# First layer's routed experts on packed rows of 128, beside the rotary part

## The chip, the cores and the metric

One core of a Trainium2 chip runs the whole kernel. The metric is device microseconds of one execution. Engines are named as in the profile: PE (TensorE, products), PEld (its weight loads), DVE (VectorE), ACT (ScalarE), POOL (GpSimd) and SP (SyncE, which issues most DMAs here).

## The reference, cut to what matters

Eight sequences of 512 rows of 128 channels go through four steps, each with a layer norm before it, a layer norm behind it and a residual. Below, the steps are called a, b, c and d.

```python
x = x + norm(attn0(norm(x)))     # a: 16 heads, 4 key heads, rotary, causal
x = x + norm(ffn0(norm(x)))      # b: shared expert + 8 experts, top 2
x = x + norm(attn1(norm(x)))     # c: 16 heads of 8 channels
x = x + norm(ffn1(norm(x)))      # d: 4 experts, top 2
```

Step b gives every row the shared expert and the weighted sum of two of eight experts (128 to 512 channels, gelu, 512 to 128, with biases). The reference computes all eight for all rows and gives weight 0 to the six that a row did not choose:

```python
sel_w, sel_idx = top_k(softmax(xf @ router_w.T + router_b), 2)
sel_w = sel_w / sel_w.sum(-1, keepdims=True)
comb = zeros.at[arange(U)[:, None], sel_idx].set(sel_w)
for e in range(8):
    acc = acc + comb[:, e:e+1] * ffn(xf, w1[e], b1[e], w2[e], b2[e])
out = ffn(xf, shared...) + acc
```

Step d does the like with four experts and another gelu (erf in place of the tanh form), and its two weights are not normalised again.

## The kernel before, in words

Sequences are pipelined. One turn i (six equal ones, i from 1 to 6) does, in this order on PE:
- `phase_b(i)`: step b of sequence i beside the maxima of step c of sequence i-1. `interleave` (line 76) writes the order: the first experts' parts, three "stacks" (keys and queries of c spread out), then 16 times a "max" (four products whose result fills banks 0 to 3, `c_max_scores`, line 675) with expert parts between, then "split" and "turn" (the maxima become rows). `c_max` (line 1405) is DVE's reduction of those four banks; the next "max" waits for it. All nine experts (eight routed, one shared) are computed for all 512 rows: an "up" part is one product of 512 columns (line 760), a "down" part four products of 128 columns (line 768), four of each to an expert. DVE adds each expert's result, weighted, to `acc` (line 1517).
- `c_main(i-1)`: the attention of step c, 32 exponentials of 1024 columns on ACT (line 1114).
- `phase_a(i+1, "d", i-1)`: the rotary part of step a of sequence i+1 beside the first three experts of step d of sequence i-1. Five pairs of projections (lines 519, 525) are rotated by DVE (`a_rotate`, 1334), summed by POOL (390, 391), split into a high part by ACT (`a_high`, 1059) and a low part by DVE (`a_low`, 1343), written to DRAM by SP ("rotated", lines 343 and 345, 512 KB each) and fetched back in another layout (keys, lines 338 and 339; queries, line 355, four DMAs of 256 KB for each group of four heads).
- `a_main(i+1)`: 16 heads of step a, in steps of one head (`a_maxima`, `a_normalise`, transposes at line 578). The input norm of step c stands at DVE's steps 13 and 14.
- `bridge(i+1, i-1)`: output norm of a, the fourth expert of d, the projections of c, routing of b.

SP's order in the rotary part is fixed: for each p from 0 to 4 write high, write low, wait for both, fetch (`a_rope`, line 328). SP's DMAs share one queue (q1). After the sixth turn `phase_b(7)`, `c_main(6)` and `phase_end` (line 974) follow: step c of sequence 7 with step d of sequence 6 between its eight groups of scores ("quads"), then step d of sequence 7.

Of the kernel before, what the change touches and what calls it, by code (L numbers as in the profile page):

```python
# [22 lines left out]
NF = FF // P  # L23
EPS = 1e-5
# [18 lines left out]
QUADS = NB * H1 // GROUPS  # L43
SINGLES = 2 * NB * GROUPS
# [18 lines left out]
def beside_attention(k, n):  # L63

    pieces = expert_pieces(n)
    after = [p for p in pieces if k == "d" and p[1] == n - 1 and p[0] in ("up", "down")]
    return [p for p in pieces if p not in after], after

def put_off(k, b):

    return k == "b" and 1 <= b < NSEQ - 1

def interleave(k, b, n):

    pieces = expert_pieces(n)
    head, body, tail = pieces[:NF], pieces[NF:-2 * NB], pieces[-2 * NB:]  # L80
    order, used = list(head), 0
    for u, gap in enumerate((NF, NB - 1, 0)):
        order.append(("stack", u, 0))
        order += body[used:used + gap]
        used += gap
    while ("bias", 0, 0) not in body[:used]:
        order.append(body[used])
        used += 1
    order.append(body[used])
    rest, at = body[used + 1:], 0  # L90
# [5 lines left out]
    if put_off(k, b):  # L96
        tail = tail[:NB - 1]
    return order + [("split", 0, 0)] + tail[:NB // 2] + [("turn", 0, 0)] + tail[NB // 2:]

def sandwich_kernel(nc, io):
    with ExitStack() as ctx:
# [25 lines left out]
        def sem(name):  # L128
# [21 lines left out]
        euler = sb("euler", [P, NB * E0])  # L150
# [27 lines left out]
               nc.alloc_sbuf_tensor_at("hid1", [P, NF, T], F32, offset=r_p[0] + 16384)]  # L178
        rh = nc.alloc_sbuf_tensor_at("rh", [P, 2, T], F32, offset=r_p[0] + 16384)
# [23 lines left out]
        rm = sb("rm", [P, 4, NB])  # L203
        assert top[0] <= nc.sbuf_usable_end, (top[0], nc.sbuf_usable_end)
# [3 lines left out]
        rotated = nc.dram_tensor("rotated", [1 + NG, 2, P, 2, T], F32).ap()  # L208

# [12 lines left out]
        pch = {k: sem("pch_" + k) for k in ("ai", "ao", "bi", "bo", "ci", "co", "di", "do", "rope")}  # L222
# [18 lines left out]
        c_x3 = sem("c_x3"); c_zt = sem("c_zt"); c_att = sem("c_att")  # L241
# [5 lines left out]
        f_y = {k: sem("y_" + k) for k in "bd"}; f_acc = {k: sem("acc_" + k) for k in "bd"}  # L247
        d_rh_ps = sem("d_rh_ps"); d_rh = sem("d_rh")
# [15 lines left out]
        def s_bank(k, b):  # L264

            return 6 if ending(k, b) else SBANK

        def rh_bank(b, f):

            return 5 + f if ending("d", b) else RHBANK[f]  # L270
# [6 lines left out]

        def xt_bank(k, b):

            if ending(k, b):  # L280
                return 4
            if k == "a" or k == "c" and isinstance(b, int) and b == NSEQ - 1:
                return 5
            return YBANK if k == "c" else SBANK

        def xt_tile(k, b):

            if (k, b) == ("d", NSEQ - 1):
                return xta
            return xtb if k in ("c", "d") or isinstance(b, int) and b == 0 and k == "b" else xta  # L290

        def y_bank(k, b, e):
# [4 lines left out]
            if put_off(k, b):  # L297
                return VBANK if e == n - 1 else YBANK
# [22 lines left out]
        def _(sp):  # L321
# [5 lines left out]

            def a_rope(b):

                if not (isinstance(b, int) and b == 0):  # L330
                    sp.wait_ge(res_done["a"], b)
                    sp.dma_start(x0[:], x_dram[b]).then_inc(a_in, 16)
                def keys(heads, landed):
                    for r in range(4):
                        src = rotated[0, r // 2, :, r % 2, :].rearrange("(h j) t -> j h t", j=HALF)[:, heads, :]
                        rows = slice(HALF * r, HALF * r + HALF)
                        swapped = slice(HALF * ((r + 2) % 4), HALF * ((r + 2) % 4) + HALF)
                        sp.dma_start(ks1[rows, heads, :].bitcast(F32), src).then_inc(landed, 16)
                        sp.dma_start(ks2[swapped, heads, :].bitcast(F32), src).then_inc(landed, 16)

                for p in range(1 + NG):
                    sp.wait_ge(a_hi, 5 * b + p + 1)
                    sp.dma_start(rotated[p, 0], hi[:, p % 2].bitcast(F32)).then_inc(a_scr, 16)
                    sp.wait_ge(a_lo, 5 * b + p + 1)
                    sp.dma_start(rotated[p, 1], lo[:, p % 2].bitcast(F32)).then_inc(a_scr, 16)
                    if p == 2:
                        keys(slice(1, KV0), a_kst)
                    sp.wait_ge(a_scr, 160 * b + 32 * p + 32)
                    if p == 0:
                        keys(slice(0, 1), a_kst0)  # L350
                        continue
                    for r in range(4):
                        src = rotated[p, r // 2, :, r % 2, :].rearrange("(h j) t -> j h t", j=HALF)
                        rows = slice(HALF * r, HALF * r + HALF)
# [6 lines left out]
            for i in range(1, NSEQ - 1):  # L361
                a_rope(i + 1)
# [1406 lines left out]
```

## Time and profile before

| what | us |
|---|---|
| median of 3 runs (2009.95 to 2020.33) | 2018.03 |
| the profiled execution's own time | 2018.14 |
| its span, first to last instruction | 2016.1 |
| PE busy in it | 1900.6 (94%) |
| DVE busy | 1296.3 (64%) |
| ACT busy | 1136.3 (56%) |
| POOL busy | 269.6 (13%) |
| mean granted clock of PE | 0.976 |

The page gives busy time by engine, the span in slices, the DMA queues, and the costliest groups of instructions. A busy share is a mean over stretches with different limits. A turn of this kernel has five stretches that can be cut out by times (us from the start of the span), and a row for a stretch gives each engine's busy time in it, PE's granted clock (1.00 is 2.4 GHz, 0.50 is 1.2 GHz) and the DMA engines' share. A row of a timeline is: start, duration until the group's end, engine, line, operation, output and input, count, and in brackets the idle time before it and who ended it.

### The profile page before, as it was taken

The numbers are of one execution on the slowest core, as the hardware profiler recorded it, in microseconds if no ns is written. First come the engines' busy times: TensorE is split into PE (matmuls) and PEld (weight loads), VectorE is DVE, ScalarE is ACT, GpSimd is POOL, SyncE is SP. The second block draws the span as 40 slices with busy tenths as digits, with TensorE's granted clock in tenths as the row PEclk, the third lists the DMA queues.
The fourth block names the chain that finished last, engine by engine and source line by source line (L and its number), as shares of the span: only waits on it lengthen the run. The fifth ranks groups of instructions, "written<-read, shape, count | busy, mean of one in ns | idle before, by whom it ended". The sixth has DMA issues, their size and how long they took to land.

```text
span 2016.1 us, 32037 instructions
## 1 busy us (share of the span) xinstructions
PE 1900.6 (94%) x12232; PEld 1207.0 (60%) x12232; DVE 1296.3 (64%) x3123; ACT 1136.3 (56%) x2145; POOL 269.6 (13%) x401
## 2 busy tenths in 40 slices
PE   4989989999999999999999999999999999997997
PEld 2757756467664676647765477646766467663535
DVE  4872867388573885658765676737867388573633
ACT  2844753748537674466646575474753758437452
POOL 4030010040101301021010401004010030101001
PEclk7999999999999999999999999999999999999879
DMA  5716000052000710007000260004300062000000
GB/s 172 250 61 176 1 6 1 1 157 74 11 1 1 207 24 11 1 25 206 1 12 1 70 162 7 6 1 130 101 12 1 1 173 58 6 1 1 1 1 11
DMA packets 45938, 107.95 MB, mean 54 GB/s; under 512 B 7117, under 2 KB 8154, under 8 KB 45274
## 3 DMA queue, kind: packets, MB, share of 16 engines
q1 hardware_dynamic: 45114, 103.81, 18.1%
q8 instruction: 97, 1.59, 0.3%
q0 software_dynamic: 672, 2.10, 0.3%
q14 instruction: 55, 0.45, 0.1%
HBM read 61.85 MB, written 44.04 MB: 53 GB/s over the span
## 4 chain that ended last, share of the span: by engine, by line
PE 72%; DVE 16%; ACT 6%; issue 4%; POOL 1%; DMA 1%; DVEq 0%; POOLq 0%; ACTq 0%
PE ps L768 17%; PE ps L760 16%; PE ps L578 7%; PE ps L587 6%; PE ps L728 3%; PE ps L563 3%; ACT pt L1114 3%; PE ps L597 3%; PE ps L564 3%; DVE pb L1363 2%; PE ps L685 2%; DVE nm L1354 2%; PE ps L709 2%; DVE prods L1340 2%; DVE acc L1517 1%
## 5 line engine op out<-in xcount | busy, mean ns | idle before, releaser
L1126 ACT ACTIVATE hid<-ps,f0b 128x512 f32<-128x512 f32 x288 | 196.3, 688 | 307.1 <-PE ps L760 287.5
L1074 ACT ACTIVATE pb<-ps,nm 128x128 f32<-128x128 f32 (+3 forms) x512 | 268.3, 531 | 128.2 <-DVE nm L1354 127.6
L768 PEld LDWEIGHTS ps<-f0w,hid 128*128 128x128 f32 x2304 | 271.8, 192 | 41.3 <-issue 38.6
L1408 DVE TENSOR_REDUCE nm<-ps 128x4 f32<-128x2048 f32 x112 | 256.4, 2290 | 62.3 <-PE ps L685 62.3
L768 PE MATMUL ps<-f0w,hid 128*128 128x128 f32 x2304 | 289.6, 279 | 0.0
L1354 DVE TENSOR_REDUCE nm<-ps 128x1 f32<-128x128 f32 (+3 forms) x512 | 233.4, 485 | 58.4 <-PE ps L564 57.7
L760 PE MATMUL ps<-xta,f0w 128*128 128x512 f32 x504 | 239.3, 606 | 2.2 <-ACT xta L1051 2.2
L378 POOL TENSOR_SCALAR rstd<-mv 128x2 f32<-128x2 f32 x128 | 27.8, 217 | 1565.9 <-DVE mv L1293 1563.4
L1114 ACT ACTIVATE pt<-ps 128x1024 f32<-128x1024 f32 x224 | 210.0, 1024 | 11.7 <-PE ps L713 11.2
L1517 DVE SCALAR_TENSOR_TENSOR acc<-ps,comb,acc 128x128 f32<-128x128 f32 x416 | 116.8, 343 | 124.9 <-PE ps L768 124.5
L563 PE MATMUL ps<-ks,qs 128*128 128x128 f32 (+3 forms) x512 | 181.7, 368 | 0.0
L578 PE MATMUL ps<-ident,pb 128*128 128x128 f32 x1280 | 168.2, 279 | 6.7 <-DVE pb L1363 6.6
L564 PE MATMUL ps<-ks,qs 128*128 128x128 f32 (+3 forms) x512 | 166.4, 325 | 0.0
L1363 DVE TENSOR_SCALAR pb<-pb,rsum 128x128 f32<-128x128 f32 (+3 forms) x512 | 163.2, 383 | 4.5
L578 PEld LDWEIGHTS ps<-ident,pb 128*128 128x128 f32 x1280 | 140.1, 142 | 40.5 <-DVE pb L1363 31.4
L587 PE MATMUL ps<-ptt,v 128*64 128x512 f32 (+3 forms) x1024 | 164.3, 444 | 0.0
L1126 ACT ACTIVATE hid<-ps,f1b 128x512 f32<-128x512 f32 x128 | 87.2, 687 | 118.2 <-PE ps L760 104.7
L760 PEld LDWEIGHTS ps<-xta,f0w 128*128 128x128 f32 x504 | 87.8, 190 | 91.5 <-issue 80.9
L728 PE MATMUL ps<-pt,vs 128*9 128x512 f32 x896 | 117.1, 595 | 15.6 <-ACT pt L1114 10.7
L768 PEld LDWEIGHTS ps<-f1w,hid 128*128 128x128 f32 x1024 | 118.9, 192 | 15.5 <-issue 8.8
L1421 DVE COPY zt<-ps 128x512 f32<-128x512 f32 x28 | 19.4, 692 | 165.8 <-PE ps L728 165.8
L768 PE MATMUL ps<-f1w,hid 128*128 128x128 f32 x1024 | 122.5, 277 | 3.7 <-ACT hid L1126 2.8
(178 smaller groups left out, 2792.2 us busy)
## 6 DMA issues: line engine op xcount, KB each, us to landing
qs<-rotated SPq DMA_DIRECT2D x128, 256.0 KB, 5.0
rotated<-hi SPq DMA_DIRECT2D x40, 512.0 KB, 4.2
rotated<-lo SPq DMA_DIRECT2D x40, 512.0 KB, 4.1
ks<-rotated SPq DMA_DIRECT2D x64, 192.0 KB, 6.0
f0w<-f0w SPq DMA_DIRECT2D x2, 2304.0 KB
ks<-rotated SPq DMA_DIRECT2D x64, 64.0 KB, 2.0
x<-x SPq DMA_DIRECT2D x9, 256.0 KB, 2.7
f1w<-f1w SPq DMA_DIRECT2D x2, 1024.0 KB
```

The costliest lines, as they stand in the source:

```text
L563: pe.matmul(s, q, ks1[:, h // 4, 0:n], start=False, stop=False, skip_group_check=True)
L564: pe.matmul(s, q, ks2[:, h // 4, 0:n], start=False, stop=True, skip_group_check=True).then_inc(a_s, 1)
L578: last = pe.transpose(ps[:, bank, col:col + P], pb[:, h % 2, SEG[i] + P * kb:SEG[i] + P * kb + P], ident[:])
L587: last = pe.matmul(ps[64 * s:64 * s + 64, 7, P * kb:T], v0[:, kb, D0 * kv:D0 * kv + D0], ptt[:, (2 * j + s) % 3, TSEG[kb]:TSEG[kb] + n], s ...
L760: pe.matmul(ps[:, up_bank(k, b, u), :], g["w1"][:, e, m * P:m * P + P], xt_tile(k, b)[:], start=True, stop=True).then_inc(f_h[k], 1)
L768: last = pe.matmul(ps[:, y_bank(k, b, e), m * P:m * P + P], hid[e % 2][:, f, m * P:m * P + P], g["w2"][:, e, f, :], start=(f == 0), stop=( ...
L1074: act.activation(pb[:, h % 2, SEG[i]:SEG[i] + n], ps[:, u % 4, 0:n], ACT.Exp, bias=nm[:, u % 8:u % 8 + 1], accum_out=sums[:, h % 2, i:i + ...
L1114: act.activation(pt1[:, w % 4], ps[:, bank:bank + 2, :], ACT.Exp, scale=SC1).then_inc(c_exp, 1)
L1126: act.activation(hid[e % 2][:, m, :], ps[:, up_bank(k, b, u), :], ACT.Gelu_apprx_tanh if k == "b" else ACT.Gelu, bias=g["b1"][:, e, m:m + ...
L1354: dve.tensor_reduce(nm[:, u % 8:u % 8 + 1], ps[:, u % 4, 0:P * (u % NB + 1)], AX_X, ALU.max, negate=True).then_inc(a_nm, 1)
L1363: last = dve.tensor_scalar(seg, seg, rsum[:, h % 2, i:i + 1], None, ALU.mult)
L1408: dve.tensor_reduce(nm1[:, i, :, hq], ps[:, 0:GROUPS, :], AX_X, ALU.max, negate=True).then_inc(c_nm, 1)
```

## The change

For sequences 1 to 7, step b's eight routed experts no longer run on all 512 rows. Each row is copied, once for each of its two experts, into a slot of 15 blocks of 128 rows. Blocks 0 to 7 belong to experts 0 to 7; seven extra blocks take the rows of experts with more than 128. The extra blocks' experts are known at run time only, so that their weights are fetched from DRAM at an address from a register. Sequence 0 keeps the nine dense experts.

The steps, by engine:
- In `phase_b(i)` PE adds up, by products with a triangle and with ones, each row's rank in its experts (`ranks_of`); POOL works out the slots in some 40 small instructions (`dispatch`) and scatters the rows to DRAM with eight indirect DMAs. SP reads the extra experts' numbers into registers, fetches their biases, the first two experts' weights and the packed rows (`dispatched`).
- In `phase_a(i+1)`, beside the rotary part, PE runs the 15 blocks: transposes in groups of four, per block four up products and four down products, all of 128 columns. DVE copies the results pair by pair (`block_out`), SP writes them to DRAM (`give_back`) and fetches the further extra experts' weights into two alternating buffers (`expert_of`). These buffers lie over the queries of heads 8 to 15, so that the fetches of those two groups come after all blocks.
- POOL gathers each row's two results with eight indirect DMAs (`gather`); DVE adds them to the shared expert's result (`combine`) and does b's output norm, all in steps 9 to 11 of `a_main`.
- The shared expert's up part comes at the end of the maxima, its down part, with the bias product, in the rotary part.
- Step d of sequence i-1: its router stays in the rotary part, its first expert moves to the bridge, the three others to the next turn's maxima.
- At the end: seventh sequence's blocks alone (`last_blocks`), then three experts of d, then the projections, stacks and score groups of c of sequence 7.

Nothing is done on the host, and the reference's computation is unchanged.

```diff
-def interleave(k, b, n):
+def block_of(n):
+    g, q = n // 4, n % 4
+    return (2 * g + q, None) if q < 2 else (E0 + 2 * g + q - 2, 2 * g + q - 2)
+def second_stage(d):
...
+        ups = {e: [("up", e, f) for f in range(NF)] for e in range(E1)}
+        downs = {e: [("down", e, t) for t in range(NB)] for e in range(E1)}
+        order += [("weights", "d", 0)] + ups[1][:2] + [("stack", 0, 0), ("bias", "d", 0)] + ups[1][2:]
+        order += [("rank", 0, 0), ("stack", 1, 0)] + downs[1] + [("stack", 2, 0), ("weights", "b", 0)] + ups[2]
+        rest = downs[2] + ups[3] + downs[3]
+    at = 0
     for v in range(QUADS):
         order.append(("max", v, 0))
         while at < len(rest) * (v + 1) // QUADS:
             order.append(rest[at])
             at += 1
...
+    return order + [("split", 0, 0)] + [("shared", 0, f) for f in range(NF)] + [("turn", 0, 0)]
```

SP:

```diff
+            def expert_of(i, j, e):
+                if j >= 2:
+                    sp.wait_ge(k_y, BLOCKS * (i - 1) + 4 * (j // 2 - 1) + 3 + j % 2)
+                sp.dma_start(w1x[j % 2][:], io["f0w1"][:, bass.ds(e, 1), :]...).then_inc(s_wx[j % 2], 16)
+                sp.dma_start(w2x[j % 2][:], io["f0w2"][:, bass.ds(e, 1), :, :]...).then_inc(s_wx[j % 2], 16)
+            def give_back(i, m):
+                sp.wait_ge(k_ev, PAIRS * (i - 1) + m + 1)
...
+            def rest_of_blocks(i, experts):
+                for m in range(2, PAIRS):
+                    if m < EXTRA - 2:
+                        expert_of(i, m + 2, experts[m + 2])
+                    give_back(i, m)
+            def beside_blocks(b, i, experts):
+                put(b, 0)
+                fetch(b, 0)
+                put(b, 1)
+                fetch(b, 1)
+                put(b, 2)
+                keys(slice(1, KV0), a_kst)
+                fetch(b, 2)
+                expert_of(i, 2, experts[2])
+                put(b, 3)
+                give_back(i, 0)
+                expert_of(i, 3, experts[3])
+                give_back(i, 1)
+                put(b, 4)
+                rest_of_blocks(i, experts)
+                for n in range(4):
+                    sp.wait_ge(s_back[n], 32 * i)
+                fetch(b, 3)
+                fetch(b, 4)
```

PE:

```diff
+            def block_up(i, n):
+                row, j = block_of(n)
...
+                if j is not None:
+                    pe.wait_ge(s_wx[j % 2], 32 * ((4 - j % 2) * (i - 1) + j // 2 + 1))
+                for f in range(NF):
+                    w = f0w1[:, row, f * P:f * P + P] if j is None else w1x[j % 2][:, f * P:f * P + P]
+                    last = pe.matmul(ps[:, 4 + n % 2, f * P:f * P + P], w, xbt[:, n // 4 % 2, n % 4 * P:n % 4 * P + P],
+                                     start=True, stop=True)
+                last.then_inc(k_h, 1)
+            def blocks_from(i, first, end):
+                for n in range(first, end):
+                    block_down(i, n)
+                    if n + 2 < BLOCKS:
+                        if n % 4 == 0 and n + 4 < BLOCKS:
+                            block_turn(i, n // 4 + 1)
+                        block_up(i, n + 2)
+            def phase_a(a, d, i):
+                a_second(a, 0)
+                pe.wait_ge(c_att, d + 1)
+                a_pair(a, 1)
+                a_pair(a, 2)
+                pe.wait_ge(a_v, 2 * a + 2)
+                shared_and_router(i, d, a)
+                a_pair(a, 3)
+                pe.wait_ge(a_prod, 5 * a + 3)
+                block_turn(i, 0)
+                d_logits(d)
+                block_up(i, 0)
+                block_up(i, 1)
+                a_pair(a, NG)
+                blocks_from(i, 0, BLOCKS - 2)
+                a_scores(a, 0)
+                blocks_from(i, BLOCKS - 2, BLOCKS)
+                a_main(a, "x", i)
```

ACT (`blocks_with` is a gelu of four times 128 columns for each block) and DVE:

```diff
+                a_high(a, 1)
+                blocks_with(i, 1, 3)
+                a_high(a, 2)
+                blocks_with(i, 3, 5)
+                a_high(a, 3)
+                blocks_with(i, 5, 7)
+                a_high(a, 4)
+                blocks_with(i, 7, BLOCKS)
...
+                routing_weights("d", d)
+                a_rotate(a, NG)
+                block_out(i, 0)
+                a_low(a, 2)
+                block_out(i, 1)
+                block_out(i, 2)
+                a_low(a, 3)
+                block_out(i, 3)
+                a_low(a, 4)
+                for m in range(4, PAIRS - 1):
+                    block_out(i, m)
+                a_maxima(a, 0, range(NB))
+                a_normalise(a, 0)
+                block_out(i, PAIRS - 1)
...
+                    if blocks is not None and s == H0 // 2 + 1:
+                        combine(blocks)
+                    if blocks is not None and s == H0 // 2 + 2:
+                        b_out_stats(blocks)
+                    if blocks is not None and s == H0 // 2 + 3:
+                        b_out_scale(blocks)
```

POOL, after the rotary sums of the turn:

```diff
+            def gather(i):
+                for n in range(4):
+                    pool.wait_ge(s_back[n], 32 * i)
+                pool.wait_ge(a_scr, 160 * min(i + 2, NSEQ))
+                for c in range(2):
+                    for t in range(NB):
+                        pool.indirect_dma_start(yg[:, c, t, :], None, back, bass.IndirectOffsetOnAxis(places[:, c, t:t + 1], 0),
+                                                bounds_check=BLOCKS * P - 1).then_inc(s_yg, 16)
```

## Rows read from the trace of the kernel before

**Rows 1.** The page, part 1: busy time of each engine and share of the span.

```profile
PE 1900.6 (94%) x12232; PEld 1207.0 (60%) x12232; DVE 1296.3 (64%) x3123; ACT 1136.3 (56%) x2145; POOL 269.6 (13%) x401
```

**Rows 2.** Windows of turn 3: length, busy by engine, PE clock, DMA share, GB/s.

```profile
791.41:842.44 51.03, 50.74 (x300) 33.22 (x299) 40.35 (x39) 16.50 (x24) 0.00 (x0) 1.00 0.00 1
842.44:850.44 8.00, 8.00 (x52) 5.60 (x52) 3.75 (x7) 4.88 (x8) 0.00 (x0) 1.00 0.00 0
850.44:880.49 30.05, 27.91 (x252) 7.93 (x248) 5.48 (x19) 29.96 (x33) 1.85 (x4) 1.00 0.01 1
880.49:932.61 52.12, 49.54 (x265) 33.47 (x265) 40.59 (x99) 22.06 (x36) 20.86 (x23) 0.97 0.48 136
932.61:1004.57 71.96, 70.38 (x522) 51.76 (x521) 54.91 (x160) 52.85 (x146) 1.94 (x4) 1.00 0.23 64
sum 241.19, PE 233.89 PEld 149.28 DVE 161.64 ACT 141.65 POOL 32.45; mean PE 33.41 PEld 21.33 DVE 23.09 ACT 20.24 POOL 4.64
```

**Rows 3.** DVE by line, 791.1 to 845.7: busy, mean ns, idle before.

```profile
L1408 DVE TENSOR_REDUCE nm<-ps 128x4 f32<-128x2048 f32 x16 | 36.6, 2290 | 8.9 <-PE ps L685 8.9
L1517 DVE SCALAR_TENSOR_TENSOR acc<-ps,comb,acc 128x128 f32<-128x128 f32 x28 | 7.8, 342 | 2.1 <-PE ps L768 2.1
```

**Rows 4.** PE's timeline: a score group, an expert's up, an expert's down part.

```profile
794.98 0.50 PE L685 MATMUL ps<-kst,qst 32*128 32x512 f32 x4 [0.29 <-DVE nm L1408]
...
842.88 3.70 PE L760 MATMUL ps<-xta,f0w 128*128 128x512 f32 x8
...
922.22 3.73 PE L768 MATMUL ps<-f1w,hid 128*128 128x128 f32 x32
```

**Rows 5.** SP's timeline: the second query group's fetch, the write behind it.

```profile
924.22 1.85 SPq L355 DMA_DIRECT2D qs<-rotated  x4
926.12 0.43 SPq L343 DMA_DIRECT2D rotated<-hi  x1
```

**Rows 6.** Landings: a write issued at 899.5, then those issued 926 to 927.

```profile
rotated<-hi SPq DMA_DIRECT2D x1, 512.0 KB, 2.6
...
rotated<-hi SPq DMA_DIRECT2D x1, 512.0 KB, 10.7
rotated<-lo SPq DMA_DIRECT2D x1, 512.0 KB, 11.7
qs<-rotated SPq DMA_DIRECT2D x1, 256.0 KB, 10.2
```

**Rows 7.** PE's timeline after a pause; windows with the clock at half.

```profile
906.54 1.34 PE L519 MATMUL ps<-xta,wqa 128*128 128x512 f32 x2 [1.88 <-DVE prods L1341]
...
1859.50:1869.70 10.20, 7.54 (x21) 3.06 (x21) 3.50 (x5) 5.36 (x9) 0.93 (x3) 0.51 0.00 0
...
1903.70:1941.00 37.30, 35.46 (x156) 10.81 (x156) 19.93 (x34) 16.23 (x17) 0.00 (x0) 0.50 0.00 1
```

**Rows 8.** ACT's timeline, an exponential of 128 columns; DVE's subtraction, all calls.

```profile
928.49 0.37 ACT L1074 ACTIVATE pb<-ps,nm 128x128 f32<-128x128 f32 x1 [2.53 <-DVE nm L1354]
...
L1348 DVE TENSOR_TENSOR lo<-oab,hi 128x1024 fp32r<-128x1024 f32 x40 | 51.4, 1285 | 22.7 <-ACT hi L1064 22.5
```

**Rows 9.** PE's timeline, transposes of heads 11 to 14: one start a step.

```profile
978.22 1.31 PE L578 MATMUL ps<-ident,pb 128*128 128x128 f32 x10
982.32 1.31 PE L578 MATMUL ps<-ident,pb 128*128 128x128 f32 x10
986.50 1.31 PE L578 MATMUL ps<-ident,pb 128*128 128x128 f32 x10
991.11 1.31 PE L578 MATMUL ps<-ident,pb 128*128 128x128 f32 x10 [0.40 <-DVE pb L1363]
```

**Rows 10.** The groups by line: POOL's DMAs of the output.

```profile
L403 POOL DMA_DIRECT2D out<-x x8 | 5.0, 620 | 15.9 <-DVE x L1329 15.9
```

**Rows 11.** PE's timeline near the end: last projections of c; rows of maxima.

```profile
1851.34 1.02 PE L643 MATMUL ps<-xtb,w1q 128*128 128x512 f32 x2
...
1899.58 0.60 PE L922 MATMUL ps<-ident,nmw 128*128 128x128 f32 x4
```

More of the change, by code:

```diff
@@ L23 @@
 NF = FF // P
+DISPATCH = 26
+PREPARED = 3 + E0
 EPS = 1e-5
@@ L60, in expert_pieces @@
     return order
[L63 to L73, printed above, removed]
-def interleave(k, b, n):
[L79 to L90, printed above, removed]
+def block_of(n):
+    g, q = n // 4, n % 4
+    return (2 * g + q, None) if q < 2 else (E0 + 2 * g + q - 2, 2 * g + q - 2)
+def second_stage(d):
+    order = []
+    if d is None:
+        order += [("stack", 0, 0), ("rank", 0, 0), ("stack", 1, 0), ("stack", 2, 0), ("weights", "b", 0)]
+        rest = []
+    else:
+        ups = {e: [("up", e, f) for f in range(NF)] for e in range(E1)}
[4 more added lines that the diff above has]
+    at = 0
     for v in range(QUADS):
@@ L346, in a_rope @@
                     if p == 2:
                         keys(slice(1, KV0), a_kst)
[L348 to L354, printed above, removed]
-                        sp.dma_start(qs[rows, 4 * (p - 1):4 * p, :].bitcast(F32), src).then_inc(a_qst[p - 1], 16)
+                    fetch(b, p)
@@ new lines, in block_down @@
+            def block_down(i, n):
+                row, j = block_of(n)
+                pe.wait_ge(k_g, BLOCKS * (i - 1) + n + 1)
+                if n >= 4 and n % 2 == 0:
+                    pe.wait_ge(k_ev, PAIRS * (i - 1) + n // 2 - 1)
+                for f in range(NF):
+                    last = pe.matmul(ps[:, 6 + n // 2 % 2, n % 2 * P:n % 2 * P + P], hidb[:, n % 4, f, :],
+                                     f0w2[:, row, f, :] if j is None else w2x[j % 2][:, f, :],
+                                     start=(f == 0), stop=(f == NF - 1))
+                last.then_inc(k_y, 1)
@@ L865, in bridge @@
             def bridge(a, d):
-                after = beside_attention("d", E1)[1] if d is not None else []
-                for what, e, m in after[:NF]:
-                    piece("d", d, what, e, m)
+                if d is not None:
+                    for m in range(NF):
+                        piece("d", d, "up", 0, m)
                 to_channels("c", a - 1)
-                for what, e, m in after[NF:]:
-                    piece("d", d, what, e, m)
+                if d is not None:
+                    for m in range(NB):
+                        piece("d", d, "down", 0, m)
@@ L1016, in phase_end @@
                 pe.wait_ge(c_exp, 32 * c + 32)
-                pieces_of(ups[13:16])
-                pieces_of(downs[12:16])
+                for m in range(1, NF):
+                    piece("d", d, "up", E1 - 1, m)
+                pieces_of("down", E1 - 1)
             pe.wait_ge(s_ident, 16)
```

864 lines of the change are left out of this document (566 added, 298 removed).

## The prediction

> **What bounds the kernel now.** I read the page first, for the engines' shares: PE is busy 94% of the span, DVE 64% [rows 1]. Alone that says: take work off PE. So I then cut one turn (of six equal ones, 241.2 us each) into its stretches [rows 2] and looked in each for the second-busiest engine. The reader is to see three things. Maxima stretch (51.0 us): PE 50.7, but DVE 40.4, and the same window by DVE line has 16 reductions of 2.29 us plus 28 short sums [rows 3]; PE's timeline there shows the next group of scores starting the moment a reduction ends, with PE idle before it [rows 4]. DVE is hardly behind PE. Rotary stretch (52.1 us): PE 49.5, DVE 40.6, and the only one in which DMA is heavily used. SP's timeline shows its order there, and the landings show a queue: a 512 KB write that takes 2.6 us with nothing ahead takes 10.7 and 11.7 us when issued behind key and query fetches [rows 5, 6]. Attention of the last layer (30.05 us): ACT 29.96, untouched by the change.
>
> **The change, part by part.** The sum is made against the profiled execution: 2018.14 us, span 2016.1 and 2.0 around it. The median of the three runs is 2018.03, so the two are one number here.
>
> *PE work.* One dense expert is 3.70 us up and 3.73 us down [rows 4]. Eight go, 59 us a turn. Fifteen packed blocks come: 4 up and 4 down products of 128 columns each; 16 such take 3.73 us (two instructions each), so 0.233 and, with its hand-over, about 0.245 us each: 1.96 us a block, 29.4 us, plus four groups of transposes at about 0.55. PE is relieved of some 28 us a turn. The steps below ask where that goes.
>
> *Maxima stretch (first score group to first exponential, 59.0 us now).* Left on PE are three last-layer experts and the shared up part. DVE keeps 16 x 2.29 = 36.6 us, and the score group (0.50 us) needs the banks that the reduction reads, so a step cannot be under 2.29 + 0.50 + some 0.08 = 2.87 us. Fifteen steps and two sums that stick out by about 0.6 us: 44.3 against 51.0, a gain of 6.7. The tail (four shared up products, turn, exponential table now loaded after the row copy) is some 7.1 for 8.0. If PE's clock falls, with PE now half idle, the score group costs 1.0 us and the gain is gone. I take 5 of 0 to 8 us, as the clock is 1.00 in the maxima now [rows 2] but was half where PE worked in short bursts [rows 7]. The head before it (routing, two expert parts, stacks) is as long as now: one up and one down part fewer, but ranks and a second weight transpose more, 16.6 us each; nothing.
>
> *Rotary stretch: nominal.* The shared part's bias products add 1.15 us. The fifth rotary pair starts at 906.54 now, after a PE wait of 1.88 [rows 7]; transposes, logits and two up parts take the place of the last-layer parts ahead of it and of that wait, so that the first block's down product can start at about 908.2. From there PE needs 28 parts of 0.98 and three transposes, 29.1 us, then the first scores (1.6) and a softmax before the first transposes (about 2.5 that nothing covers): 941.1 for 932.6, so +8.5 us were nothing late. ACT has 60 activations of 128 columns: one takes 0.37 us [rows 8], 22 us in all beside PE's 29; not the bound.
>
> *Rotary stretch: the weights.* Seven blocks need an expert that a register picks, 512 KB each. Two are loaded in the stretch before. The third is issued on SP behind everything up to the fetch of the second query group, and the last part of that fetch, issued at about 925.6, now lands 10.2 us later, at 935.8 [rows 5, 6]. The queue ahead was already full in the kernel before, so moving the low part of the third rotation earlier by some 3 us does not help. The third expert then lands where the two halves of the write behind that fetch land now: 926.12 + 10.7 = 936.8 and some 1.5 us after. PE wants it for block 6, at 908.2 + 9 x 0.98 + 1.1 = 918.1: a wait of **19 us**. Queued behind this wait on PE is the down part of block 5; DVE's copy of that pair stands ahead of the low part of the fourth rotation; SP waits for this before it issues the fourth expert. So: 937.1 + up and down part at half clock 3.9, copy 0.5 (an estimate, from 256 of the 2048 columns that take 2.29), subtraction 1.3 [rows 8], issues 1.3, landing 3.5 (2.6 and what is ahead) = 947.6, a second wait of 6 to 7 us at block 7. The fifth expert hangs in the same way on block 7 and the fifth rotation: about 4 us at block 10. The sixth is there; the seventh costs about 0.5. With the parts that remain the first transposes stand at 977: +44.6, and with the clock up throughout +40.2. I take **+42**; if only the first wait stays, +29.
>
> *The clock's place in this.* After the pause of 1.88 us two products of 512 columns took 1.34 us, where two of the eight in 3.70 take 0.93 [rows 4, 7]; where PE worked 7.5 of 10.2 us in short bursts, the granted clock was 0.51, which is the lower of its two levels [rows 7]. The Trainium skill, page "TensorE: Matmul & The Clock Gate", section "HAM oscillation — how this bites in real kernels", says that small row counts which wait by DMA for the next weights start each piece cold. By that rule every one of the four waits is paid for a second time; by the rows alone only the long ones are. My 42 stays; by the page the term would be an estimated 45.
>
> *First-layer attention heads (72.0 us).* The combine, the output norm and its scaling move into steps 9 to 11 of DVE. A step is 4.10 us, and the input norm that already stands there stretched two of them to 4.18 and 4.61 [rows 9], 0.6 us for twelve instructions. The output norm is as long; the eight sums are 7.8 / 28 x 8 = 2.2 us [rows 3]. Between 1 (as the norm) and 5 (nothing absorbed) I take 3. The gathers are hidden: the blocks' rows are back at about 980, step 9 is at 1010. Their price on POOL is not in the trace; a plain POOL transfer holds it 0.62 us [rows 10], so eight are 5 us or more, and they hurt from 3.7 us apiece.
>
> *Scatter and slot arithmetic* (POOL, some 40 small instructions and 8 scatters): hidden under maxima and attention, 80 us; if that cover were gone, the blocks' first transposes would wait. Rank products, mask sum and row loads: under 1 us, beside other work.
>
> *Sum of a turn:* +42 + 3 - 5 = **+40**, six times 240. The first turn has no last-layer experts in its head: -8.
>
> *The end.* The seventh sequence's blocks have no rotary part beside them. From 1851.34 to 1899.58 the kernel now does projections, stacks and eight score groups with the sixth sequence's experts between [rows 11]. Afterwards this is a line: the attention before ends 12 us earlier (1837.6), 20.5 us to the first block, 30 of blocks with weights nearly in time on an empty queue, 20.5 to the second expert's sum, on which the combine is queued in DVE, 12 of combine and norms, 11.5 of projections and stacks, 25 of score groups at 3.1, 1.5 of split: 1959.7 for 1899.6, **+60** (50 to 75).
>
> Total: 2018.1 + 240 - 8 + 60 = **2310 us**.
>
> **The rivals.**
> - *Weights in time.* If the expert loads do not stand behind the rotary traffic, a turn is +8.5 + 3 - 5 = +6.5, and the time 2018 + 39 - 8 + 60 = 2109. For it: 512 KB with nothing ahead land in 2.6 us [rows 6]. The Trainium skill, page "DMA: Bandwidth & Descriptors", section "Queues, rings and completion order", says completion is "not FIFO per issuing engine", which is the door to this case. Against it: each landing of this stretch comes in order of issue, and a write that came after the fetch landed after it [rows 6]. The same section says that each engine consumes its ring in order, and the trace agrees. Chance 0.17.
> - *PE's work decides (faster).* Place: the maxima stretch. If the reductions overlapped so that only PE's 18 us of scores and parts counted, it would fall by 32 us, a turn would be -20, and with 35 at the end for 60 the time 1925. It decides if a step can be under 2 us; against it, 2.29 us in every one of 16 rows and PE idle at the hand-over [rows 3, 4]. Chance 0.06.
> - *Clock and gathers.* The clock stays at half through the maxima (no gain there, +5) and each gather takes 5 us or more, so that DVE waits at step 9 (some +11): 2310 + 96 = 2406. For it: 37 us at 0.50 late in the kernel, with PE hardly idle [rows 7]. Chance 0.11.
>
> **How the numbers follow.** My forecast has 0.62: the turn between +21 (one wait, full gain of 8) and +54 gives 2190 to 2405 with the end's bounds. With the chances above and 0.04 for something near the present time, the range of 8 in 10 leaves out the faster case, the same, most of the weights-in-time case and the upper tail: 2120 to 2405. A measurement of this kernel can tell 0.5%, 10 us. Faster by more than that 0.06, within it 0.03, slower 0.91.
>
> **What would show it.** Right: two long PE waits a turn before up parts on the picked weights, released by their DMA, about 19 and 6 us; a granted clock of half behind them; score groups 2.9 us apart in the maxima with PE idle; SP's third expert load issued after the second query fetch. Wrong: blocks that run through at 2 us each; score groups closer than 2.8 us; a turn under 245 us. The forecast falls if the rotary stretch stays under 65 us.

## The result, and the profile after

Before 2013.99 us, after 2368.71 us (medians of four runs each, 2006.78 to 2020.33 and 2367.18 to 2369.80): 1.176 times as long, with a 95% interval of 1.172 to 1.181. The profiled execution took 2369.8 us, its span is 2368.0. The forecast was slower, 2310 us, in a range of 2120 to 2405.

PE's busy time, in the first part of the page, hardly fell although eight dense experts a turn went, as the mean granted clock fell from 0.976 to 0.846; its share is down from 94% to 79% [rows 1]:

```profile
PE 1881.8 (79%) x11819; PEld 1239.5 (52%) x11819; DVE 1258.9 (53%) x2990; ACT 1133.3 (48%) x2386; POOL 435.3 (18%) x778
```

Turn 3 by stretch, columns as in [rows 2]: maxima, tail, attention of the last layer, rotary part, heads.

```profile
880.44:928.50 48.06, 34.05 (x129) 18.82 (x128) 35.33 (x19) 4.92 (x7) 8.53 (x11) 0.53 0.19 54
928.50:938.83 10.33, 9.50 (x36) 5.34 (x36) 6.91 (x21) 4.38 (x6) 2.54 (x5) 0.70 0.04 13
938.83:970.14 31.31, 28.12 (x242) 7.25 (x240) 4.36 (x15) 30.07 (x34) 1.84 (x4) 0.95 0.02 6
970.14:1067.40 97.26, 65.18 (x396) 54.81 (x395) 35.28 (x79) 33.98 (x88) 19.12 (x19) 0.81 0.45 134
1067.40:1143.07 75.67, 71.46 (x520) 53.11 (x521) 59.66 (x181) 53.38 (x146) 13.54 (x27) 0.98 0.17 37
```

Against [rows 2] the rotary stretch has 45.1 us more, and nothing comes back for it: maxima and tail together take 58.4 for 59.0, with the clock at 0.53 in the maxima where it was 1.00. Attention has 1.3 more, the heads 3.7.

PE's timeline in the rotary stretch, the rows of the first down part and of the up parts with a wait ahead of them (in brackets: the wait, and what ended it). Four times PE stands before an up part on picked weights. Loads ended the three long waits, and the part behind them takes 2.04 us for 1.06; ACT ended the fourth, of 0.36 us:

```profile
1001.13 1.05 PE L1067 MATMUL ps<-f0w,hidb 128*128 128x128 f32 x8
...
1027.09 2.04 PE L1056 MATMUL ps<-xbt,w1x 128*128 128x128 f32 x8 [16.89 <-DMA w2x<-f0w]
...
1037.58 2.05 PE L1056 MATMUL ps<-xbt,w1x 128*128 128x128 f32 x8 [6.94 <-DMA w2x<-f0w]
...
1049.32 2.05 PE L1056 MATMUL ps<-xbt,w1x 128*128 128x128 f32 x8 [4.41 <-DMA w2x<-f0w]
...
1059.38 1.13 PE L1056 MATMUL ps<-xbt,w1x 128*128 128x128 f32 x8 [0.36 <-ACT hidb L1497]
```

SP's timeline beside it: the third expert (L415, L416) is issued behind the fetch of the second query group; the next low part only after the first long wait; the fourth expert behind that:

```profile
1013.96 1.73 SPq L396 DMA_DIRECT2D qs<-rotated  x4
1015.89 0.36 SPq L415 DMA_DIRECT2D w1x<-f0w  x1
1016.35 0.38 SPq L416 DMA_DIRECT2D w2x<-f0w  x1
...
1032.26 0.33 SPq L385 DMA_DIRECT2D rotated<-lo  x1
...
1033.25 0.69 SPq L415 DMA_DIRECT2D w1x<-f0w  x1
```

The landings of the two issues at 1015.9 and 1016.4 (KB each, us from issue to landing), where [rows 6] has 2.6 for 512 KB with nothing ahead:

```profile
w1x<-f0w SPq DMA_DIRECT2D x1, 256.0 KB, 10.0
w2x<-f0w SPq DMA_DIRECT2D x1, 256.0 KB, 10.6
```

DVE's timeline in the maxima: a step is 3.20 us, 2.29 of reduction and 0.91 of waiting for a score group, which now takes 0.80 on PE for the 0.50 of [rows 4]:

```profile
884.46 2.29 DVE L1791 TENSOR_REDUCE nm<-ps 128x4 f32<-128x2048 f32 x1 [0.91 <-PE ps L892]
887.66 2.29 DVE L1791 TENSOR_REDUCE nm<-ps 128x4 f32<-128x2048 f32 x1 [0.91 <-PE ps L892]
```

The end, in windows: to the first block, the blocks, the experts of d and the combine, projections to the first rows of maxima, the rest. Before, the first four of these were one window of 51.98 us (in the second fence, with the rest after it).

```profile
2127.90:2152.59 24.69, 18.30 (x93) 13.06 (x93) 8.51 (x30) 5.03 (x6) 3.71 (x8) 0.79 0.00 0
2152.59:2186.50 33.91, 30.99 (x254) 30.07 (x254) 5.93 (x24) 19.87 (x64) 2.91 (x1) 0.95 0.35 102
2186.50:2216.68 30.18, 23.70 (x135) 15.97 (x133) 10.84 (x42) 8.97 (x14) 11.67 (x16) 0.97 0.09 25
2216.68:2258.48 41.80, 15.99 (x65) 7.25 (x65) 21.58 (x17) 7.94 (x13) 0.29 (x1) 0.54 0.00 0
2258.48:2368.00 109.52, 93.16 (x552) 48.35 (x552) 46.94 (x134) 50.61 (x60) 11.61 (x19) 0.87 0.02 6
```

```profile
1847.60:1899.58 51.98, 43.37 (x241) 26.49 (x242) 33.09 (x66) 19.77 (x30) 7.13 (x10) 0.90 0.00 1
1899.58:2016.10 116.52, 100.97 (x554) 49.31 (x552) 48.08 (x138) 50.70 (x60) 11.58 (x19) 0.80 0.02 5
```

Before, the score groups of the end had the last experts' parts between them. Now they stand alone (PE busy 16.0 of 41.8 us), and blocks, experts and projections stand in a line ahead of them.

### The profile page after: what moved, and what is told of

It is laid out like the page before. It is cut to its first block, busy times and chain, and to the rows that moved or that the text cites. A ratio compares the mean times of both kernels' runs of the same rounds, so it can differ in the third digit from the quotient of the medians.

```text
span 2368.0 us, 32510 instructions
## 1 busy us (share of the span) xinstructions
PE 1881.8 (79%) x11819; PEld 1239.5 (52%) x11819; DVE 1258.9 (53%) x2990; ACT 1133.3 (48%) x2386; POOL 435.3 (18%) x778
## 4 chain that ended last, share of the span: by engine, by line
PE 53%; DVE 24%; DMA 8%; ACT 6%; issue 5%; SPq 2%; POOL 1%; DVEq 0%; POOLq 0%; ACTq 0%
DVE nm L1791 10%; DMA w2x<-f0w 5%; PE ps L962 5%; PE ps L785 5%; PE ps L972 5%; PE ps L794 4%; PE ps L1056 4%; PE ps L892 4%; DMA rotated<-lo 3%; DVE pb L1740 3%; PE ps L932 3%; DVE nm L1731 3%; ACT pt L1429 3%; PE ps L1067 3%; PE ps L804 2%
## 5 line engine op out<-in xcount | busy, mean ns | idle before, releaser
L1056 PE MATMUL ps<-xbt,w1x 128*128 128x128 f32 x392 | 74.0, 349 | 183.2 <-DMA w2x<-f0w 181.4
L1934 DVE COPY yb<-ps 128x256 f32<-128x256 f32 (+1 forms) x56 | 22.7, 406 | 348.5 <-PE ps L1067 348.5
L785 PE MATMUL ps<-ident,pb 128*128 128x128 f32 x1280 | 171.6, 282 | 27.5 <-DVE pb L1740 23.7
L892 PE MATMUL ps<-kst,qst 32*128 32x512 f32 x448 | 86.7, 765 | 122.8 <-DVE nm L1791 122.0
L972 PE MATMUL ps<-f1w,hid 128*128 128x128 f32 x1024 | 173.9, 336 | 4.1 <-ACT hid L1439 2.8
L972 PEld LDWEIGHTS ps<-f1w,hid 128*128 128x128 f32 x1024 | 156.9, 240 | 31.6 <-issue 21.1
L1497 ACT ACTIVATE hidb<-ps,b1x 128x128 f32<-128x128 f32 x196 | 56.1, 372 | 234.4 <-PE ps L1056 234.4
L1056 PEld LDWEIGHTS ps<-xbt,w1x 128*128 128x128 f32 x392 | 66.1, 255 | 188.7 <-issue 182.1
L932 PE MATMUL ps<-pt,vs 128*9 128x512 f32 x896 | 124.4, 628 | 16.4 <-ACT pt L1429 11.3
L593 POOL DMA_INDIRECT yg<-back,places x56 | 58.7, 1049 | 425.8 <-DMA back<-yb 410.0
L892 PEld LDWEIGHTS ps<-kst,qst 32*128 32x128 f32 x448 | 31.8, 274 | 196.3 <-DVE nm L1791 190.6
```

The costliest lines, as they stand in the source:

```text
L785: last = pe.transpose(ps[:, bank, col:col + P], pb[:, h % 2, SEG[i] + P * kb:SEG[i] + P * kb + P], ident[:])
L892: last = pe.matmul(ps[:, g, :], qst[rows, hq, i * P:i * P + P], kst[rows, hq, :], start=True, stop=True)
L932: last = pe.matmul(ps[32 * g:32 * g + D1 + 1, 6 + hg % 2, :], vs[:, kb, 4 * hg + g, :], pt1[:, (2 * y + g // 2) % 4, g % 2, :], start=(kb ...
L972: last = pe.matmul(ps[:, y_bank(k, b, e), m * P:m * P + P], hid_of(k, b, e)[:, f, m * P:m * P + P], g["w2"][:, e, f, :], start=(f == 0), s ...
L1056: last = pe.matmul(ps[:, 4 + n % 2, f * P:f * P + P], w, xbt[:, n // 4 % 2, n % 4 * P:n % 4 * P + P], start=True, stop=True)
```

## The experiments

Two questions were put: what are the 45 us of the rotary stretch, and where did the 5 us of the maxima go? All times are medians of four runs; the kernel before was 2012.5 (first four) and 2012.2 us (the others) beside them. "Rotary" is turn 3's stretch. Turns differ: over the six turns of each profiled execution, from the last exponential to the first transposes, its mean is 51.7 us before, 98.1 after, 69.7 in e1, 87.1 in e2, 80.0 in e3, 72.1 in e2b, 72.3 in e6 (68.8 to 75.0) and 70.6 in e7. "Idle" is PE's idle time ahead of the up parts on picked weights over the whole run, from the groups by line.

| kernel | us | ratio to before (95%) | rotary | idle |
|---|---|---|---|---|
| after | 2368.7 | 1.176 (1.172 to 1.181) | 97.3 | 183.2 |
| e1 | 2189.3 | 1.086 (1.082 to 1.091) | 70.6 | - |
| e2 | 2295.9 | 1.141 (1.136 to 1.145) | 86.7 | 123.3 |
| e3 | 2257.0 | 1.121 (1.116 to 1.126) | 79.2 | 79.9 |
| e2b | 2213.1 | 1.100 (1.095 to 1.104) | 72.1 | 55.0 |
| e6 | 2201.0 | 1.092 (1.088 to 1.096) | 72.5 | 48.4 |
| e4 | 2355.5 | 1.170 (1.165 to 1.175) | 97.6 | |
| e5 | 2338.1 | 1.160 (1.155 to 1.165) | 97.8 | |
| e7 | 2166.5 | 1.076 (1.072 to 1.080) | 67.7 | |
| e8 (one run) | 2360.0 | | 98.0 | |

**e1: weights that are there.**

```diff
-                    w = f0w1[:, row, ...] if j is None else w1x[j % 2][...]
+                    w = f0w1[:, row % E0, ...]
-                    pe.wait_ge(s_wx[j % 2], 32 * ((4 - j % 2) * (i - 1) + j // 2 + 1))
```

(the down part likewise; `expert_of` issues nothing)

> The seven extra blocks use expert weights that already lie in SBUF (row of a fixed expert instead of the picked one), so the loads of the picked experts and PE's waits for them are left out; all products stay. Theory (late weights): the rotary stretch falls from 97.3 us to 60 to 64 (nominal 60.6), with no PE wait before an up part; a turn about 35 us shorter, total 2155 us (2140 to 2175). Rival (the blocks' own cost: many short products, half clock): the rotary stretch stays above 80 us and the total above 2265.

Measured 2189.3 us and 70.6 for the rotary stretch: between the two. The loads and what hangs on them are worth 26.7 us a turn, not the 33.5 that the forecast put between nominal and late. PE's and ACT's timeline show what was under them:

```profile
956.30 2.07 PE L1062 MATMUL ps<-f0w,hidb 128*128 128x128 f32 x8 [5.90 <-ACT hidb L1492]
```

```profile
954.17 1.06 ACT L1374 ACTIVATE hi<-oab 128x1024 fp32r<-128x1024 f32 x1 [6.14 <-DMA rotated<-lo]
```

ACT's fifth high part needs the buffer of the third, so it waits until the third rotation's write has landed, and this write stands in the same queue behind the same fetches. The activations of the blocks are queued on ACT behind it. PE's waits in this stretch (0.75 and 5.90 us for ACT; 1.70 for DVE's copy, which itself waited for the write of earlier results) and the three parts from 956.30 on, which are 1.87, 1.71 and 1.49 us long from start to start instead of 0.89, come to 10.8 us; without them 59.8, where the nominal was 60.6. So, by subtraction, the nominal counted PE about rightly and overlooked a second transfer that was late for the same reason, and that the first one hid.

**e2: SP's order alone.**

```diff
                 put(b, 2)
-                keys(slice(1, KV0), a_kst)
-                fetch(b, 2)
                 expert_of(i, 2, experts[2])
...
+                    if m == EXTRA - 2 and late is not None:
+                        keys(slice(1, KV0), a_kst)
+                        fetch(late, 2)
```

> Only SP's order: the third expert's load goes ahead of the key fetches and the second query fetch, which go behind the seventh expert's load. Theory: the third expert is issued near 1007.5 instead of 1015.9 with only the first query fetch and one write ahead of it, lands near 1014, and PE's first wait is 3 to 5 us for 16.9; the second and third wait (6.9 and 4.4) stay, as they hang on the low parts behind DVE's copies; rotary stretch about 84, total 2290 us (2275 to 2310). Rival (bandwidth, not order): it lands 10 us after issue as now, first wait 8, total about 2315. Rival (the moved fetches come too late for head 4): the gain is given back in the heads, total above 2340.

The total, 2295.9, is the one that the theory gave, and so, within 1 us, is the landing: the third expert, issued at 983.2, took 6 to 7 us behind the first query fetch and one rotation's writes, and landed 44.7 us after the attention's end, for 43.6. The first wait is the rival's 8 us all the same, since PE wanted block 6 after 36.5 us, where in the kernel after it was 39.8. The rival of the moved fetches fell: the heads took 74.0 us. The 1.7 less than in the kernel after (75.7) is no gain of this order, as its own turns 4 to 6 have 74.0. The second and third waits stayed, 7.25 and 4.64:

```profile
990.81 2.05 PE L1057 MATMUL ps<-xbt,w1x 128*128 128x128 f32 x8 [8.29 <-DMA w2x<-f0w]
...
1001.81 2.05 PE L1057 MATMUL ps<-xbt,w1x 128*128 128x128 f32 x8 [7.25 <-DMA w2x<-f0w]
```

**e3: a queue of their own.**

```diff
+                    if n >= 4 and n % 4 < 2 and n // 4 * 2 + n % 4 < EXTRA:
+                        expert_of(i, n // 4 * 2 + n % 4, experts[n // 4 * 2 + n % 4])
```

(in ACT's `blocks_with`, with `act.wait_ge` and `act.dma_start`; SP's `expert_of` returns for j >= 2)

> The picked experts from the third on are issued by ACT, each ahead of the activation whose product stands behind the block that frees the buffer, on ACT's own queue; SP keeps the rest of its order. Theory (order on SP's queue and the chain through the low parts): each lands 3 to 4 us after the block that frees its buffer, no wait above 1.5 us, rotary stretch 62 to 67, total 2170 us (2150 to 2195). Rival (the DMA engines themselves are full of the rotary fetches): the third expert still takes 8 to 10 us from issue to landing, first wait 5 to 7, total 2215 to 2250. Rival (ACT loses time to the issues and waits): ACT is behind PE in every block, total above 2250.

The first theory's 2150 to 2195 fell. 2257 is just above the second rival's range and in the third's (above 2250), but ACT was not behind PE in every block: all three waits below were ended by loads, and in three other turns a wait of 1.6 to 1.9 us by ACT. The landings, as medians of the issues from 965.9 to 968.7, speak for the second rival in the main; the third expert's halves took 4.8 and 6.9 us, for its 8 to 10, and the fourth's 8.8 and 10.6:

```profile
qs<-rotated SPq DMA_DIRECT2D x4, 256.0 KB, 6.3
w1x<-f0w ACTq DMA_DIRECT2D x2, 256.0 KB, 6.8
w2x<-f0w ACTq DMA_DIRECT2D x2, 256.0 KB, 8.7
```

Issued on another queue the weights come as late as what SP issues beside them: a fetch that SP issued at 966.47 took 7.1 us, a load that ACT issued at 966.48 took 6.9. PE's waits were 3.62, 1.96 and 6.41, the last for a load that went beside SP's next fetches and writes, which no block held back any more. A queue gives no bandwidth of its own here. This agrees with the Trainium skill, page "DMA: Bandwidth & Descriptors", section "Queues, rings and completion order": the queues of SP and ACT are served by the same engines, in turn.

**e2b: the chain cut** (e2's order, and):

```diff
                 expert_of(i, 2, experts[2])
+                expert_of(i, 3, experts[3])
+                sp.wait_ge(a_scr, 160 * b + 96)
                 put(b, 3)
...
                 block_out(i, 1)
+                a_low(a, 3)
                 block_out(i, 2)
-                a_low(a, 3)
+                a_low(a, 4)
```

(on ACT the fifth high part goes ahead of block 6)

> As e2, and the chain is cut: SP issues the fourth expert right behind the third, ahead of the fourth rotation's writes; DVE takes the low parts of the fourth and fifth rotation ahead of the copies of blocks 4, 5 and 6, 7, and ACT the fifth high part ahead of block 6. Theory (the later waits hang on the low parts): the wait at block 6 stays at 8 us (the same bytes are ahead), the one at block 7 (7.3 us in e2) falls under 1.5, the one at block 10 (4.6) under 3; rotary stretch 76 to 79 us for 87, total 2238 us (2220 to 2255). Rival (they hang on bandwidth): the waits at 7 and 10 stay within 2 us of e2's, total above 2275.

2213.1 us, below the range that it was given. The wait at block 7 is gone, those at blocks 10 and 11 are 0.16 and 0.80, and the one at block 6 is 5.06 for 8.3:

```profile
959.48 2.05 PE L1058 MATMUL ps<-xbt,w1x 128*128 128x128 f32 x8 [5.06 <-DMA w2x<-f0w]
...
969.62 1.13 PE L1058 MATMUL ps<-xbt,w1x 128*128 128x128 f32 x8 [0.16 <-DMA w2x<-f0w]
```

The 5.06 is no gain of the order: turn 3's blocks began late here, 30.7 us after the attention for 27.5 in e2. Over the six turns the wait at block 6 is 4.6 to 9.0 us with a mean of 7.1, in e2 5.0 to 9.2 with 7.6, about the 8 that the forecast had. The other two waits are 11 of the 15 us by which the mean stretch fell; the other 4 are, by estimate, the restarts at half clock that stood behind them.

So the second and third waits hung on the low parts, as the forecast's chain had it: DVE's copy, low part, SP's write, load. The rival (bandwidth) falls for those two. SP's, DVE's and ACT's order were changed together, so what each is worth is not shown.

**e6: everything in the order of need.**

```diff
-                fetch(b, 1)
+                sp.wait_ge(a_scr, 160 * b + 64)
                 put(b, 2)
...
+                    if m == 4 and late is not None:
+                        fetch(late, 1)
```

(with e2b's changes)

> SP's order by when a transfer is needed: behind the third rotation's writes at once the third and fourth expert, then the writes of the other rotations, the fifth and sixth expert, and only then the first query fetch, the key fetches and the second query fetch; DVE and ACT as in e2b. Theory (bytes ahead in the queue and the chain are all there is): no wait on weights above 2 us, no wait of ACT for a landed write as in e1, rotary stretch 62 to 66 us (the prediction's nominal 60.6), total 2165 us (2148 to 2190), below e1 although the weights are loaded. Rival (the nominal is too low by itself): rotary 69 us or more as in e1, total above 2190. Rival (first scores wait for the first query fetch): the gain stands as a wait before the scores, total above 2200.

2201.0 us, and 72.5 for the rotary stretch: in this turn a first wait of 2.31 for e2b's 5.06, but one of 2.59 at block 11, whose load has the first query fetch right behind it now:

```profile
964.08 1.39 PE L1060 MATMUL ps<-xbt,w1x 128*128 128x128 f32 x8 [2.31 <-DMA w2x<-f0w]
...
978.71 2.04 PE L1060 MATMUL ps<-xbt,w1x 128*128 128x128 f32 x8 [2.59 <-DMA w2x<-f0w]
```

The forecast of 62 to 66 fell, and the numbers of the first rival came out (69 or more, total above 2190), with waits on weights left in every turn. This turn's first down part came 30.7 us after the attention for 27.5 in e1, with its up parts ahead at half clock, and its waits on weights come to 5.6 us. In the other five turns it came at 27.5, and these waits come to 6.0 to 9.7, with a first wait of 3.4 to 4.1. The mean stretch is 72.3 us, in e2b 72.1: this order gained nothing there. Of the 12 us between the two medians the profiled executions show 5.5, and these lie behind the turns, in the attention of the last sequence (47.0 for 52.9 us). The rival for the first scores fell (they did not wait).

**e4 and e5: more work in the maxima.** In e4 `TIMES` is 2, each part between score groups twice:

```diff
-                        piece("d", d, what, e, m)
+                        piece("d", d, what, e, m, TIMES)
```

> Each of the twelve last-layer parts that stand between the score groups of the maxima is computed twice into the same place, so PE works more and the output is the same. Theory (half clock took the maxima's gain): the granted clock stays at 1.0, the maxima stretch is 44 to 46 us for 48.1, tail about 8 for 10.3, attention 30.1 for 31.3: 5 to 8 us a turn, total 2332 us (2318 to 2345) although PE does 11 us more. Rival (clock stays at half): steps with a part take 4.7 us, the maxima 60 to 66 us, total 2440 to 2475. Rival (DVE alone sets the maxima and the clock nothing): no change, within 6 us of 2368.7.

2355.5 us: 13 us gained of the 37, outside the range, as the clock did not stay up: in turn 3's maxima it was 0.83. PE's timeline shows the two levels side by side; a step with work is 2.90 us long and its parts run at full speed, and after a step without (2.39 us idle) the doubled part takes 3.41 for 2.05:

```profile
893.28 0.51 PE L893 MATMUL ps<-kst,qst 32*128 32x512 f32 x4 [0.42 <-DVE nm L1794]
896.18 0.51 PE L893 MATMUL ps<-kst,qst 32*128 32x512 f32 x4 [2.39 <-DVE nm L1794]
896.62 3.41 PE L975 MATMUL ps<-f1w,hid 128*128 128x128 f32 x16
```

e5 deals the repeats out:

```diff
-        rest = downs[2] + ups[3] + downs[3]
+        rest = [(what, e, m, r, 2 if what == "up" else 3) for what, e, m in downs[2] + ups[3] + downs[3]
+                for r in range(2 if what == "up" else 3)]
```

> The last-layer parts of the maxima are repeated as in e4, down parts three times and up parts twice, and dealt out so that every one of the 16 steps has two products of 0.93 us at full clock: no step leaves PE idle for 2.4 us. Theory (half clock costs 0.3 us a step, and it comes back after an empty step): granted clock 1.0, steps of 2.90 us, maxima stretch 45 to 46 us for 48.4, tail 8.0 for 9.3, attention 30.0 for 31.3: 5.5 us a turn, total 2336 us (2326 to 2346). Rival (the clock falls whatever is dealt out): steps of 4 us and more, maxima above 55 us, total above 2405.

2338.1 us, as forecast. Maxima, tail and attention of turn 3, then PE in two steps:

```profile
876.39:920.81 44.42, 37.61 (x257) 26.24 (x256) 35.33 (x19) 4.92 (x7) 8.50 (x11) 1.00 0.21 59
920.81:928.86 8.05, 7.22 (x44) 4.41 (x40) 6.89 (x21) 4.37 (x6) 1.88 (x4) 1.00 0.00 1
928.86:960.17 31.31, 28.12 (x242) 7.37 (x240) 4.38 (x16) 30.08 (x34) 2.50 (x5) 0.95 0.03 10
```

```profile
882.47 0.51 PE L898 MATMUL ps<-kst,qst 32*128 32x512 f32 x4 [0.42 <-DVE nm L1799]
882.90 2.05 PE L980 MATMUL ps<-f1w,hid 128*128 128x128 f32 x16
885.37 0.51 PE L898 MATMUL ps<-kst,qst 32*128 32x512 f32 x4 [0.41 <-DVE nm L1799]
```

Maxima and tail are 52.5 us where after has 58.4 and before 59.0. With 20 needless parts of 0.93 us a turn the kernel is 30.6 us faster. So what was taken from PE in this stretch was worth 6.5 us as long as the clock stayed up (59.0 to 52.5), and the clock that fell with the rest of it took 5.9 of them back. The attention did not follow (31.31; in e4's turn 3 it was 29.95 at a clock of 1.00): why the clock dips there is open.

**e7: e5 and e6 together.**

> e5 and e6 together. Theory (two stretches, nothing shared): the gains add, total 2132 us (2112 to 2160), still above the kernel before, as the end keeps its 68 us and the rotary stretch some 12 a turn. Rival (the clock raised in the maxima or the queue shift the loss elsewhere): less than 20 us below e6.

2166.5 us, 34.6 below e6, where e5 alone gave 30.6: the gains add. It is above the range, since e6's miss stands. It is the fastest form that was run, and 7.6% slower than the kernel before.

**e8: no sums.** The eight `scalar_tensor_tensor` of `combine` are left out.

> The eight weighted sums that add the gathered rows to the shared expert's output are left out; the gathers and all waits stay. Theory (the heads are longer by the sums and the norm put into three steps of DVE): of the 2 to 3.7 us by which the heads exceed the kernel before, the eight sums are 1.0 to 2.2 us, the heads come to 72 to 73 us where the others have 74.0, and the total to 2350 to 2365 us. Rival (the heads wait for the gathered rows): the heads stay at 74 to 75.7 us.

The heads are 72.8 us, for 74.0 in after's turns 4 to 6 and 72.0 before: the sums are 1.2 of the 2.0 us. What the first three turns of after have besides (75.7) is the clock at their start: in the first 3.3 us it is 0.51 or 0.52 in those three turns and 1.00 in the others, and the first ten transposes take 2.29 us in turn 3 and 1.31 in turn 4. Why it is down in some turns and not in others is open. The total, 2360.0, lies in the range, but it is one run and tells no more.

## Why the prediction was right, step by step

- **Rotary stretch, +42: measured +45.1 in turn 3, +46.8 in the mean of turns 2 to 6.** The mechanism came as told. PE went on behind the third expert's landing 56.7 us after the attention's end (1027.1 less 970.4), where the forecast had 937.1 less 880.5, 56.6. The wait was 16.9 for 19, as block 6 was wanted 2.2 us later: the router's products took 3.27 us and the first two up parts 3.76, for 1.85 and 2.03 in e1. The second and third waits were 6.9 and 4.4 for "6 to 7" and "about 4". The last was 0.4 for 0.5, but ACT ended it in this turn (a load did in the first two). From the end of the first wait to the first transposes it was 40.6 us, and 39.9 in the working that gave +44.6. So the clock was down behind every long wait; the discount for it, from 44.6 to 42, was the term that did not hold. The page "TensorE: Matmul & The Clock Gate" of the Trainium skill, section "HAM oscillation — how this bites in real kernels", has the rule that work behind a long wait for a load starts cold, and the trace agrees for the three long waits (2.04 or 2.05 us for 1.06). Its case is work that is shorter than the wait for the next load. The 0.4 us are no such wait, and the part behind them took 1.13, so that the prediction had stretched the rule when it put all four waits under it; the term by the page, 45, was still the nearer one.
- **What the step missed.** "Weights in time" was given as +8.5. e1 measured +18.5 [rows 2]: the write of the third rotation would have been late next. It did not matter to the time, since the longer wait covered it; but that rival's 2109 came out as 2189 in e1, and some 57 of these 80 us are such waits (18.0 in the mean of its six turns, less 8.5).
- **Maxima and tail, -5 of 0 to 8: measured -0.6.** The sign "score groups 2.9 us apart" did not come. The step's own proviso came true: the clock fell to 0.53, the score group took 0.80, a step 3.20 for the 2.87. e5 gives the step its due: 2.90 us and 52.5 in all, for 44.3 and 7.1 forecast. The value taken was wrong; the bound held. Here the third rival was half right, at 0.11. Its other half was not: the gathers were issued 1.3 us apart, the last at 1079.8, with a median landing of 6.5 us, and DVE's sums began at 1102.6.
- **Attention, 0: measured +1.3.** Not foreseen, and its cause is open, as told above.
- **Heads, +3: measured +3.7 in turn 3, +2.7 in turns 2 to 6.** e8 shows 1.2 of sums in it; in turn 3 1.7 are the clock at the start.
- **First turn, -8: measured -7.9** (281.8 for 289.7 in the others' mean). The size is in part luck: its head, from the router to the first reduction, is 5.8 us shorter (10.6 for 16.4), where the forecast put all eight.
- **The end, +60 (50 to 75): measured +68** from the last turn's first router product on (345.0 for 276.7). Three terms in it were off: the stretch up to the attention's end came out 3.3 us shorter and not 12, with the clock at 0.76 for 1.00; attention's end to the rows of maxima took 130.6 us for 122; the rest was 7 us shorter (clock 0.87 for 0.80), which was not counted. The score groups were 3.20 apart for 3.1. This is read from windows; no run tests the end.
- **Sum.** Six turns at +49.0 for +40 are 54 us more, the end 8, less 2 before the first turn: about the 58.7 by which 2310 was short. Of the nine a turn, 4.4 are the maxima, 4.8 the rotary stretch, 1.2 the attention; heads and bridge give 1 back.
- **The rival of PE's work** fell: no reduction overlapped the next score group. Its "-20" a turn also took the weights to be in time (8.5 + 3 - 32).
- **Slips in the working.** By the rows that it used, the second half of the third expert lands at 938.3, and the sum went on with 937.1. The attention that ends "12 us earlier" than 1847.6 would end at 1835.6 and not 1837.6, and the end's terms add up to 1958.6 and not 1959.7. The 1.34 us behind the pause are two instructions, one float32 product, and not two products. None moves the forecast by more than some 7 us in the turns and 3 at the end.

Why no order of transfers saves the change: with every wait gone the rotary stretch still is 8 us longer than before (59.8 in e1's subtraction, an estimate), the best maxima give 6.5, and the end keeps its 68. PE's 28 us a turn came off where DVE's reductions set the pace and dense experts were the filling.

## What to carry to other kernels

Before work is taken off the busiest engine, look in each stretch for the engine right behind it: between reductions that set the pace, PE's parts were free, and without them PE's clock fell. A load whose address is known only at run time, behind a buffer that comes free late, belongs ahead of every transfer that is needed later, and nothing on its path may wait for the work that it feeds; how the rest was ordered behind these two made no difference here (72.1 and 72.3 us in e2b and e6). When a long wait is priced, ask which wait lies under it: here a second transfer was late in the same queue, and taking the first away gave back 27 us of 34.

## What was not expected of the hardware

More PE work made the kernel faster, 2338.1 us for 2368.7, by way of the granted clock (1.00 for 0.53 in the maxima). And a transfer issued later seems to delay one issued before it: in e6 the second half of the sixth expert, issued 1 us ahead of the first query fetch, took 6.4 us where the second half of the fifth, 1.5 us earlier, took 3.3. It landed at 978.6, when the last transfer issued ahead of it had landed at 975.5. In the six turns of e6 the sixth's took 4.4 to 6.4 us and the fifth's 3.2 to 5.5; in e2b, where no fetch follows, 3.8 to 5.4 and 3.3 to 5.6. That the fetch is the cause is the likeliest reading, but no run tests it alone.

```profile
w2x<-f0w SPq DMA_DIRECT2D x1, 256.0 KB, 3.3
...
w2x<-f0w SPq DMA_DIRECT2D x1, 256.0 KB, 6.4
```
